# Expanding a 4-bit weight chunk in every woven attention step of a decoder layer

### What is the reference?

```python
q, k, v = (split_heads(x @ w.T) for w in (wq, wk, wv))
s = q @ k.T / sqrt(128), masked to 0 <= i - j < 64
x = layernorm(x + concat_heads(softmax(s) @ v) @ wo.T)
W = NF4_CODE[codes] * absmax[block of 64]        # for gate, up and down
x = layernorm(x + (silu(x @ Wg.T) * (x @ Wu.T)) @ Wd.T)
```

### What was edited?

MID_STEPS loses its condition `n_ % 3 != 1`. It held 35 of the woven steps from 2 to 56 before, two of every three; it holds 52 after, all of them but steps 23 to 25 around the switch to the second half of the tokens. The feed-forward's 22 expanding steps have 49 chunks before (2 or 3 in a step) and 32 after (1 or 2). The total of 84 chunks, the buffers, and the work on one chunk stay as they are.

```diff
 SWITCH_STEPS = [n_ for n_, i_ in PLACED if SLOTS * SWITCH - 1 <= PLACED[n_, i_] <= SLOTS * (SWITCH + 1)]
-MID_STEPS = [n_ for n_ in range(2, STEPS) if busy(n_) and n_ % 3 != 1 and not min(SWITCH_STEPS) <= n_ <= max(SWITCH_STEPS) + 1]
+MID_STEPS = [n_ for n_ in range(2, STEPS) if busy(n_) and not min(SWITCH_STEPS) <= n_ <= max(SWITCH_STEPS) + 1]
 MID_CHUNK = {n_: f_ for f_, n_ in enumerate(MID_STEPS)}
 MID = len(MID_STEPS)
 LATE_STEPS = 22
```

### What does the profiler show before the change?

How to read it: one execution, slowest core, us unless ns; L and a number is a source line. 1 busy time by engine, 2 the same in 40 slices (tenths; PEclk the granted TensorE clock), 3 DMA queues, 4 the chain that set the end, 5 groups by cost and what they waited for, 6 DMA issues and landing times.

```text
span 1585.2 us, 25670 instructions
## 1 busy us (share of the span) xinstructions
PE 1556.6 (98%) x7792; PEld 1315.0 (83%) x7792; DVE 1155.9 (73%) x2663; ACT 1009.6 (64%) x2952; POOL 935.0 (59%) x978
## 2 busy tenths in 40 slices
PE   8999999999999999999999999999999999999997
PEld 6887888888888888888888888888888888888886
DVE  5535877787877788877778877777878777767536
ACT  5535877777777777877777877775545554554222
POOL 2645787887776787777787778672234333333212
PEclk9999999999999999999999999999999999999999
DMA  8887555655656656775655555463244242442202
GB/s 296 287 296 256 181 171 162 179 167 160 187 156 212 190 164 177 226 220 162 183 159 174 166 180 158 150 216 95 62 148 156 64 154 67 160 148 75 100 2 106
DMA packets 167593, 260.51 MB, mean 164 GB/s; under 512 B 15520, under 2 KB 124192, under 8 KB 167328
## 3 DMA queue, kind: packets, MB, share of 16 engines
q1 hardware_dynamic: 167456, 258.86, 51.7%
HBM read 169.67 MB, written 89.13 MB: 163 GB/s over the span
## 4 chain that ended last, share of the span: by engine, by line
PE 94%; DVE 2%; DMA 1%; POOL 1%; ACT 1%; issue 1%; SPq 0%; DVEq 0%; POOLq 0%; ACTq 0%
PE ps L696 23%; PE ps L763 21%; PE ps L841 19%; PE ps L860 9%; PE ps L674 6%; PE ps L744 5%; PE ps L711 5%; PE ps L731 3%; PE ps L713 2%; PE ps L780 0%; DVE acc L1135 0%; DMA wv_raw<-w_v 0%; POOL q_parts L1448 0%; DVE stats L1434 0%; DMA pair_value_mid<-xT 0%
## 5 line engine op out<-in xcount | busy, mean ns | idle before, releaser
L696 PE MATMUL ps<-xc,wc 128*128 128x512 f32 x1680 | 433.9, 395 | 3.7 <-ACT s_sb L871 3.3
L763 PE MATMUL ps<-wo_parts,o_parts 128*128 128x512 f32 x1536 | 371.8, 391 | 2.9 <-issue 2.9
L696 PEld LDWEIGHTS ps<-xc,wc 128*128 128x128 f32 x1680 | 305.1, 188 | 62.9 <-issue 5.1
L763 PEld LDWEIGHTS ps<-wo_parts,o_parts 128*128 128x128 f32 x1536 | 286.8, 188 | 64.7 <-issue 4.1
L841 PE MATMUL ps<-x_parts,ffn_w 128*128 128x512 f32 x1344 | 309.6, 389 | 0.0
L841 PEld LDWEIGHTS ps<-x_parts,ffn_w 128*128 128x128 f32 x1344 | 252.2, 188 | 52.2
L986 ACT ACTIVATE probs<-probs,neg_max 128x128 f32<-128x128 f32 x512 | 198.6, 392 | 50.7 <-DVE neg_max L1220 50.1
L1135 DVE TENSOR_TENSOR acc<-ps,acc 128x512 f32<-128x512 f32 x240 | 157.7, 681 | 64.8 <-PE ps L763 62.0
L1448 POOL TENSOR_TENSOR q_parts<-qk_raw,q_parts 128x512 fp32r<-128x512 f32 x128 | 176.1, 1381 | 17.2 <-ACT q_parts L871 17.1
L1448 POOL TENSOR_TENSOR pair_value_late<-pair_value_late,absmax_sb_late 128x256 f32<-128x256 f32 x49 | 36.2, 738 | 251.7 <-DVE pair_value_late L1205 251.7
L1448 POOL TENSOR_TENSOR wo_parts<-wo_raw,wo_parts 128x512 fp32r<-128x512 f32 x60 | 87.9, 1465 | 142.8 <-ACT wo_parts L871 142.8
(11 more groups left out here) (86 smaller groups left out, 2720.7 us busy)
## 6 DMA issues: line engine op xcount, KB each, us to landing
qk_scr<-c_sb SPq DMA_DIRECT2D x160, 256.0 KB, 3.6
qk_raw<-qk_scr SPq DMA_DIRECT2D x64, 640.0 KB, 4.4
v_parts<-v_scr SPq DMA_DIRECT2D x192, 128.0 KB, 2.9
ffn_w<-ffn_parts SPq DMA_DIRECT2D x21, 1024.0 KB, 8.8
w_raw<-w_units SPq DMA_DIRECT2D x40, 512.0 KB, 5.1
v_scr<-v_stage SPq DMA_DIRECT2D x32, 512.0 KB, 4.0
wo_raw<-w_o SPq DMA_DIRECT2D x60, 256.0 KB, 3.7
ffn_parts<-w_split_late SPq DMA_DIRECT2D x49, 256.0 KB, 2.7
```

The source lines that it names most:

```text
L696: mm = nc.tensor.matmul(to, wc[:, slot, s, k, :], xc[:, slot, m, k, :], start=(slot in (0, 1, 3) and k == 0 and n == 0), stop=(k == 1 and ...
L763: mm = nc.tensor.matmul(y_bank(n, tt), o_half(n, tt)[:, s, h, :], wo_parts[:, (HQ * gq + h) % WO_RING, m, :], start=(h == 0 and k == 0), s ...
```

### How fast was the old version?

| | |
|---|---|
| median of 3 runs | 1587.17 us (1587.09 to 1587.67) |
| profiled execution | 1587.08 us, span 1585.2 us |
| PE (TensorE) busy | 1556.6 us, 98% |
| DVE (VectorE) busy | 1155.9 us, 73% |
| ACT (ScalarE) busy | 1009.6 us, 64% |
| POOL (GpSimd) busy | 935.0 us, 59% |
| PE in the chain that ended last | 94% |
| idle of PE before the feed-forward matmuls, L841 and L860 | 0.0 us each |

### What was predicted before the run?

The prediction took TensorE as the limit where the change acts. It summed 1587.2 us before, 0 gain from the feed-forward and 1 us for order in the woven steps to 1588 us, range 1585.5 to 1600.

### What happened to the run time?

New time over old: 1.0053, so slower.

The changed kernel takes 1595.7 us (median, 1595.18 to 1598.36) against 1587.17 us, a ratio of 1.0053 with a 95% interval of 1.0039 to 1.0068: slower by 8.5 us. The profiled executions span 1593.9 and 1585.2 us, a difference of 8.7 us.

What follows compares the result with a forecast made beforehand.

Steps and rivals of the forecast that it cites:

- No gain from the feed-forward: Feed-forward: taking out 17 chunks gives nothing back, as TensorE is busy throughout; gain term 0.
- The average fits: Three woven steps: VectorE about 41, ScalarE 38.5, GpSimd at most 41.4 of 46.62 us, so each engine still fits.
- Where the order gives way: Woven steps: the addition to acc behind the merge sometimes overdraws its 0.87 us of slack before TensorE's projection; about 1 us.
- 17 steps times an estimated 0.06 us: Added woven expanding steps: slack before the projection overdrawn now and then without a pause step, about 1 us in all.
- The strongest other way: Woven steps: GpSimd falls behind, loop costs 0.3 us in each of about 45 steps, 1601 us; chance of slower 0.40.

### Why was the prediction right on the chain and wrong on its size?

The change expands a chunk of the 4-bit weights in 52 woven attention steps instead of 35. The prediction added up to 1588 us, 1 us for an order of work that would give way; the kernel took 1595.7 us. That is inside the stated range of 1585.5 to 1600 us, but for 7.7 us of it the sum had no term of the right size.

The main cause of the slowdown: five more waits of TensorE, each in the step behind one of the steps 4, 12, 20, ... 52, 1.1 us each and 5.5 of the 8.7 us by which the traces differ. In these steps, one of every eight, GpSimd makes three weight sums (2.2 us) before it scales the chunk of the step before, and everything behind the scaling (ScalarE's pair values, VectorE's merge, and its addition to the accumulator acc) comes too late for TensorE's output projection. With the scaling put first in those steps alone, and all 52 chunks kept, the kernel took 1588.23 us, 0.2 us more than the kernel before measured beside it, instead of 8.5 us more. That gives back more than 5.5 us, as the two waits of this kind that the kernel before had went too. With no chunk in those steps alone it took 1588.16 us. The second cause is the chunk of step 22 ahead of the switch to the second half of the tokens, about 2.6 us in the traces: with it taken out as well, and the scaling first, the kernel took 1585.85 us, 1.8 us less than the kernel before beside it. This cause is shown less well, as said at the end of this part.

- **No gain from the feed-forward.** The prediction gave the 17 chunks taken out of it no worth, as TensorE never waits there. That holds: the changed kernel is 8.70 us late at the end of the woven steps and 8.7 us late at the end.
- **The average fits.** It counted VectorE at about 41 us of the 46.6 us of three steps. It was 44.17 of 47.44 us in the changed kernel, so one more chunk took 6.7 us of VectorE there instead of the 3.5 us counted; from 300 to 900 us it was 524 of 600 (469 before). The load alone is not the loss: with ten more chunks than before, none of them in the eighth steps, the time was that of the kernel before within 0.05% (interval -0.05% to +0.14%). In that trace the 2.57 us wait at the switch and 1.5 us behind two short waits for VectorE stand against the two old waits that went, so the load is not free either.
- **Where the order gives way.** It named the addition to acc behind the merge, with 0.87 us of slack to the projection, as the place that would be overdrawn. That is where TensorE waits. But the addition is the last link only: with it ahead of the merge, the kernel still took 1592.05 us, and in the trace VectorE's later addition to c_sb, for one of the block products of the query and key projections, then held up the next product. The link that sets the lateness is GpSimd's order.
- **The step that failed: 17 steps times an estimated 0.06 us, 1 us in all.** The overdraft was spread as a mean over all added chunks, where the schedule repeats: 35 block products of the query and key projections, woven into every 8 steps, put the weight sums ahead of the scaling in one step of eight. The 0.87 us of slack, and a wait of ScalarE for GpSimd of 0.49 us, were read in step 33, which is none of these. A step of this place that expands and follows one that expands had lost the wait twice in the kernel before (0.66 us at 340.76 and 0.65 us at 718.46, ahead of the projections of steps 13 and 37, with ScalarE waiting 1.6 us for GpSimd). Counting such steps after the change gives seven, five of them new; 5 x 1.1 us would have been the term. Each costs 1.1 us rather than the 0.7 us of idle time: behind step 28 the projection began 2.30 us after the start of the product ahead of it, against 1.44 us in the kernel before, which is 0.86 us; the product behind the projection came 0.10 us later on top of that, and the next step took 0.18 us more.
- **The step that was missing: the switch.** The diff lets step 22 expand, the last step that does so ahead of the switch, and the load of the new tokens into the same buffer waits for the last scaling ahead of it. The load started at 504.10 us instead of 499.61. TensorE waited 2.57 us, and then ran 8 us at a granted clock of 0.79, where full speed is 2.4 GHz, so part of that time at 1.2 GHz: six matmuls of a product took 2.87 us instead of 1.61. Against that stands a wait of 1.36 us of the kernel before, which went. Alone, this chunk put the kernel before 3.0 us back in its trace, while its times, 0.08% higher (-0.01% to 0.17%), are too scattered to show it.
- **The strongest other way, slower through a loop of scaling, pair values and merge that sets the pace in about 45 steps, 1601 us**, had the right engines and the wrong reach. The loop falls behind in one step of eight and has caught up by the next: at the ends of steps 46 and 52 the delay is 7.64 us alike.

A rule of the Trainium skill bears on the margins. "SBUF — State Buffer", in the section on who interferes with whom, states that a VectorE instruction with two inputs in SBUF contends with a GpSimd instruction that reads SBUF. The trace agrees: in the eighth steps GpSimd's scaling operation took 0.91 to 0.93 us beside VectorE's split of a weight part and its taking of the bits, and 0.73 to 0.75 us where it ran earlier in the step with the scaling first. VectorE's split of a weight part took 0.42 us where no GpSimd instruction ran beside it, and up to 1.10 us (once 1.51) where one did.

What stays open: with no chunk in step 22 as the only edit, the kernel took 1595.25 us and its load took 7.0 us to its use instead of 4.5, with a wait of 2.42 us in step 24. The DMA engines moved 313 GB/s in these 7.0 us and 363 GB/s in the 4.5 us of the kernel before; why they were slow, no run shows. So the chunk of step 22 is not the only thing that can make this load late. The 0.79 us of step 34 come with a wait of 0.48 us for an addition to c_sb; ScalarE had waited 1.22 us for GpSimd's scaling in step 33, against 0.49 us before. Why GpSimd was later there was not traced; the wait is absent from some of the runs that keep the chunks.

### What carries over to other kernels?

When a periodic schedule gets more side work, don't spread its cost over the steps: find the step of the period in which the side work's chain is latest, look in the old trace for a place that already looks like that step of the new kernel, and multiply what it lost there. A wait at the end of a chain of four engines was cured here at its first late link, two lines of order on GpSimd (1588.23 us), and less well at its last, the addition on VectorE (1592.05 us). A buffer with a second use at a phase change needs its own look: who writes it last before the change.

### What did the runs show of the hardware?

In the changed kernel an idle stretch of 2.57 us of TensorE, in a stage in which it is else almost always busy, was followed by a granted clock of 0.79 over the next 8 us; the 1.36 us wait in the same step of the kernel before was not (1.00). Such a wait can cost more than its length: here 1.26 us more in the six matmuls of one product alone. It does not do so each time. With no chunk in step 22 a wait of 2.42 us at this place was followed by 0.80, and with the addition to acc put ahead of the merge one of 2.48 us was followed by 1.00.
